# Forty page buffers, an in-place residual, one-operation one-hots and a node phase of 15 unequal groups in a one-core graph layer

### Which function is being tuned?

```python
m  = relu(edge_attr @ W1.T + W1_b)            # 200000 x 256 -> 200000 x 128
m  = relu(m @ W2.T + W2_b)
m  = m @ W3.T + W3_b
dh = segment_sum(m, src, num_segments=6250) / 30
h  = layernorm(x + dh, ln1_g, ln1_b)
h2 = layernorm(h + relu(h @ d1.T + d1_b) @ d2.T + d2_b, ln2_g, ln2_b)
out = layernorm(x + h2)                       # no gain and no bias
```

### Which lines change?

Six things change together.

- 40 page buffers instead of 20 and 18 place buffers instead of 12; two neighbouring buffers share one semaphore. `LOAD_LEAD` is as it was, and ScalarE's share of the loads is issued six steps ahead instead of three.
- `xb`, a second copy of x with `be2` added by VectorE in the edge loop, goes away; GpSimd adds `be2` to `x_sb` in place in the node phase, group by group.
- VectorE makes a page's one-hot in one operation of 128x256 instead of two of 128x128.
- The last rounds have 48, 36, 30, 29 blocks instead of 50, 40, 31, 22, and `FULL_PACE` is 4.0 instead of 3.75.
- Behind the last block the first 24 pages have their one-hots made by ScalarE and VectorE as 2 to 3; GpSimd helps from the 25th on.
- The node phase has 15 groups of 1, 2, 3, nine times 4, 3, 2, 2 columns instead of twelve of 4 and one of 1.

```diff
-GROUPS = -(-BUCKETS // TPB)
-CPP = GROUPS * TPB
+CPP = -(-BUCKETS // TPB) * TPB
+NODE_COLUMNS = (1, 2, 3) + (4,) * 9 + (3, 2, 2)
+GROUPS = len(NODE_COLUMNS)
+FIRST_COLUMN = [sum(NODE_COLUMNS[:g]) for g in range(GROUPS)]
...
-ROUNDS = (12, 24, 60, 85, 67, 50, 40, 31, 22)
+ROUNDS = (12, 24, 60, 85, 67, 48, 36, 30, 29)
...
-PAGE_SLOTS = 20
-PLACE_SLOTS = 12
+PAGE_SLOTS = 40
+PLACE_SLOTS = 18
...
+ACT_LOAD_LEAD = 6
...
-FULL_PACE = 3.75
-BE2_FROM = FIRST[-4] + 20
+FULL_PACE = 4.0
...
+TAIL_MAKERS = (BY_ACT, BY_DVE, BY_DVE, BY_ACT, BY_DVE)
...
-    if q >= FIRST_PAGE[LAST]:
+    if q >= BEFORE_TAIL + POOL_BUSY:
         return LAST_MAKERS[q % len(LAST_MAKERS)]
     if q >= BEFORE_TAIL:
-        return (BY_ACT, BY_DVE)[q % 2]
+        return TAIL_MAKERS[q % len(TAIL_MAKERS)]
...
-        xb = sb("xb", [P, CPP, H])
...
+            def add_be2(s):
+
+                after(pool, dh_x_made, s)
+                n, c = columns(s), FIRST_COLUMN[s.n]
+                nc.gpsimd.tensor_tensor(x_sb[:, c:c + n, :], x_sb[:, c:c + n, :], BE2.unsqueeze(1).to_broadcast([P, n, H]),
+                                        ALU.add).then_inc(xb_made[s.slot], 1)
+
             pool.wait_ge(row_made, 1)
-            pool.wait_ge(xb_ready, GROUPS)
             for s in steps(GROUPS, 2, HB):
                 if s.ahead(NORM3).exists(GROUPS) and not last(s.ahead(NORM3)):
                     third_input(pool, nc.gpsimd, s.ahead(NORM3))
                 if s.ahead(HB).exists(GROUPS):
                     add_d2b(s.ahead(HB))
+                    add_be2(s.ahead(HB))
...
-                for q in PAGES_AT.get(i + PLACE_LEAD + 1, []):
+                for q in PAGES_AT.get(i + ACT_LOAD_LEAD, []):
                     if loader(q) == BY_ACT:
                         load_page(act, ACTIVATION, q, page_starts, q == FIRST_LOAD_BY_ACT)
...
-            def make_hot_place(q, t):
-                if t == 0:
-                    used(dve, page_ready, q)
-                    until(dve, page_summed, q - PLACE_SLOTS + 1)
-                op = nc.vector.tensor_scalar(hot_place[q % PLACE_SLOTS][:, t, :], minus_iota[:],
-                                             page_in[q % PAGE_SLOTS][:, t, PLACE:PLACE + 1], None, ALU.is_equal)
-                if t == PAGE_TILES - 1:
-                    op.then_inc(places_by_dve, 1)
+            def make_hot_place(q):
+                loaded(dve, q)
+                until(dve, page_summed, q - PLACE_SLOTS + 1)
+                nc.vector.tensor_tensor(hot_place[q % PLACE_SLOTS], minus_iota[:].unsqueeze(1).to_broadcast([P, PAGE_TILES, P]),
+                                        page_in[q % PAGE_SLOTS][:, :, PLACE:PLACE + 1].to_broadcast([P, PAGE_TILES, P]),
+                                        ALU.is_equal).then_inc(places_by_dve, 1)
```

More of the change, by code:

```diff
@@ L32 @@
 BUCKETS = -(-NODES // P)
-GROUPS = -(-BUCKETS // TPB)
-CPP = GROUPS * TPB
+CPP = -(-BUCKETS // TPB) * TPB
+NODE_COLUMNS = (1, 2, 3) + (4,) * 9 + (3, 2, 2)
+GROUPS = len(NODE_COLUMNS)
+FIRST_COLUMN = [sum(NODE_COLUMNS[:g]) for g in range(GROUPS)]
+assert sum(NODE_COLUMNS) == BUCKETS and max(NODE_COLUMNS) <= TPB
 PADDED_NODES = P * CPP
@@ L161 @@
 TAIL_PAGES = 4
+POOL_BUSY = 24
 LAST = len(ROUNDS) - 1
@@ L399, in build @@
         pads_in = sems("pads_in", len(ROUNDS))
-        page_ready = sems("page_ready", PAGE_SLOTS)
+        page_ready = sems("page_ready", PAGE_SLOTS // 2)
         apart_made = sem("apart_made")
@@ L424, in build @@
         hb_ready = sems("hb_ready", 2)
-        xb_ready = sem("xb_ready")
+        xb_made = sems("xb_made", 2)
         row_made = sem("row_made")
@@ L435, in build @@
         EDGE_COLS = sum(WEIGHT_COLS[name] for name in ("w1", "b1", "w2", "b2"))
-        X_GROUPS = 2
-        X_DMAS = -(-GROUPS // X_GROUPS)
+        X_COLUMNS = 8
+        X_DMAS = -(-CPP // X_COLUMNS)
         EARLY_CONSTS, RANK_CONSTS, DVE_CONSTS = 4, 6, 11
@@ L441, in columns @@
         def columns(s):
-            return min(TPB, BUCKETS - s.n * TPB)
+            return NODE_COLUMNS[s.n]
         def last(s):
@@ L450, in third_input @@
             after(eng, normed_ready[1], s)
+            after(eng, xb_made, s)
             after(eng, y_made[2], s.ahead(-1))
@@ L457, in third_input @@
             apart(eng)
-            op.tensor_tensor(y[2][q][:, 0:n], scaled2[:, 0:n], xb[:, s.n * TPB:s.n * TPB + n, :], ALU.add).then_inc(y_made[2][q], 1)
+            op.tensor_tensor(y[2][q][:, 0:n], scaled2[:, 0:n], x_sb[:, FIRST_COLUMN[s.n]:FIRST_COLUMN[s.n] + n, :], ALU.add).then_inc(y_made[2][q], 1)
         def load_page(eng, kind, q, starts, first):
@@ L477, in load_page, with loaded @@
                           buffers[r][bass.ds(starts.pop(q), PAGE), :].rearrange("(p t) f -> p t f", t=PAGE_TILES)
-                          ).then_inc(page_ready[q % PAGE_SLOTS], 16)
+                          ).then_inc(page_ready[q % PAGE_SLOTS // 2], 16)
+        def loaded(eng, q):
+            eng.wait_ge(page_ready[q % PAGE_SLOTS // 2], (q // PAGE_SLOTS + 1) * 32)
         block = ctx.enter_context(nc.Block())
@@ L512, in load_node_weights, with load_x @@
                     "p (k f) -> p k f", f=H)).then_inc(node_weights_in, 16)
-            def load_x(first, count):
-                first, end = first * TPB, min(first + count, GROUPS) * TPB
+            def load_x(k):
+                first, end = k * X_COLUMNS, min((k + 1) * X_COLUMNS, CPP)
                 sp.dma_start(x_sb[:, first:end, :], x[:, first:end]).then_inc(x_all_in, 16)
@@ L533, in _ @@
                 if x_from <= i < x_from + 2 * X_DMAS and (i - x_from) % 2 == 0:
-                    load_x((i - x_from) // 2 * X_GROUPS, X_GROUPS)
+                    load_x((i - x_from) // 2)
             def store(s):
@@ L538, in store @@
                 n = columns(s)
-                sp.dma_start(out[:, s.n * TPB:s.n * TPB + n, :], normed[2][s.slot][:, 0:n]).then_inc(stored[s.slot], 16)
+                sp.dma_start(out[:, FIRST_COLUMN[s.n]:FIRST_COLUMN[s.n] + n, :], normed[2][s.slot][:, 0:n]).then_inc(stored[s.slot], 16)
             for s in steps(GROUPS, 2, 0):
@@ L581, in make_hot_place @@
             def make_hot_place(q):
-                used(pool, page_ready, q)
+                loaded(pool, q)
                 until(pool, page_summed, q - PLACE_SLOTS + 1)
@@ L587, in make_hot_place @@
                 op.then_inc(places_by_pool, 1)
-            for q in range(FIRST_PAGE[LAST], PAGES):
+            for q in range(BEFORE_TAIL, PAGES):
                 if maker(q) == BY_POOL:
@@ L619, in make_hot_place @@
                 k = n % 2
-                used(act, page_ready, q)
+                loaded(act, q)
                 until(act, places_by_act, n - 1)
@@ L761, in sum_page @@
             def sum_page(q):
-                used(pe, page_ready, q)
+                loaded(pe, q)
                 until(pe, (places_by_act, places_by_dve, places_by_pool)[maker(q)], made(maker(q), q + 1))
@@ L807, in turn_agg @@
                 for t in range(columns(s)):
-                    mm = nc.tensor.transpose(rank_ps[:, t, :], node_sums[:, s.n * TPB + t, 0:H], ident[:])
+                    mm = nc.tensor.transpose(rank_ps[:, t, :], node_sums[:, FIRST_COLUMN[s.n] + t, 0:H], ident[:])
                 mm.then_inc(agg_turned[s.slot], 1)
@@ L946, in take_slots @@
                 if r >= SLOT_RINGS:
-                    used(dve, page_ready, FIRST_PAGE[r - SLOT_RINGS + 1] - 1)
+                    loaded(dve, FIRST_PAGE[r - SLOT_RINGS + 1] - 1)
                 nc.vector.tensor_copy(slot_bucket_i[r % SLOT_RINGS][:], slot_bucket[:]).then_inc(dve_step, 1)
@@ L1011, in spread_b2 @@
                 nc.vector.tensor_copy(b2_rows[:], b2_sb[:, 0:1].to_broadcast([P, P])).then_inc(b2_made, 1)
[L1013 to L1020, removed]
             def take_h2(b):
@@ L1035, in _ @@
                 adds = list(PAGES_AT.get(i - 1, []))
-                hots = [(q, t) for q in PAGES_AT.get(i + PLACE_LEAD, []) if maker(q) == BY_DVE for t in range(PAGE_TILES)]
+                hots = [q for q in PAGES_AT.get(i + PLACE_LEAD, []) if maker(q) == BY_DVE]
                 ranking = 0 <= i + RANK_LEAD - 1 < BLOCKS
@@ L1042, in _ @@
                 elif hots:
-                    make_hot_place(*hots.pop(0))
+                    make_hot_place(hots.pop(0))
                 for q in adds[1:2]:
@@ L1083, in _ @@
                     count_hot(b)
[L1084 to L1087, removed]
+                for q in hots:
+                    make_hot_place(q)
             dve.wait_ge(node_weights_in, 32)
+            dve.wait_ge(x_all_in, 16 * X_DMAS)
             nc.vector.tensor_tensor(be1_d2b[:], BE1, D2B, ALU.add).then_inc(row_made, 1)
@@ L1111, in first_input @@
             def first_input(s):
-                q, c = s.slot, s.n * TPB
+                q, c = s.slot, FIRST_COLUMN[s.n]
                 after(dve, dh_done, s)
```

### Where does the old version spend its time?

How to read it: one execution, slowest core, us unless ns; L and a number is a source line. 1 busy time by engine, 2 the same in 40 slices (tenths; PEclk the granted TensorE clock), 3 DMA queues, 4 the chain that set the end, 5 groups by cost and what they waited for, 6 DMA issues and landing times. The chain is left out here.

```text
span 2267.1 us, 48514 instructions
## 1 busy us (share of the span) xinstructions
PE 1949.9 (86%) x11451; PEld 1434.6 (63%) x11451; DVE 1490.8 (66%) x5491; ACT 1409.1 (62%) x3464; POOL 1606.1 (71%) x1685
## 2 busy tenths in 40 slices
PE   7789887887887888788989899999999899898796
PEld 4466555555555556566666666666777667677575
DVE  8666655655555555566666776777777767675695
ACT  2177554455555555566666667767777676795497
POOL 5777777777777777777777777777777777744243
PEclk9999999999999999999999999999999999999998
DMA  9998877767777777778889889989999999986201
GB/s 273 294 271 260 252 219 231 208 199 228 226 226 237 214 223 220 232 242 261 263 245 285 258 262 298 281 273 342 305 294 277 311 310 280 325 233 179 62 20 39
DMA packets 349992, 547.62 MB, mean 242 GB/s; under 512 B 58448, under 2 KB 271824, under 8 KB 349712
## 3 DMA queue, kind: packets, MB, share of 16 engines
q1 hardware_dynamic: 241056, 233.09, 36.7%
q10 hardware_dynamic: 58608, 205.63, 29.6%
q0 software_dynamic: 50048, 105.80, 13.3%
HBM read 374.55 MB, written 169.74 MB: 240 GB/s over the span
## 5 line engine op out<-in xcount | busy, mean ns | idle before, releaser
L573 POOL DMA_INDIRECT bucket_rows<-rows_sb,dest x1564 | 1519.8, 972 | 494.8 <-issue 413.3
L766 PE MATMUL sum_ps<-pages_sb,places_sb 128*128 128x130 f32 x4856 | 722.7, 289 | 71.5 <-DVE node_sums L1004 56.3
L766 PEld LDWEIGHTS sum_ps<-pages_sb,places_sb 128*128 128x128 f32 x4856 | 644.0, 200 | 187.8 <-issue 185.4
L742 PE MATMUL h_ps<-edge_in,weights_sb 128*128 128x512 f32 x1564 | 760.3, 609 | 0.0
L613 ACT ACTIVATE h<-h_ps,weights_sb 128x512 f32<-128x512 f32 x391 | 268.2, 686 | 747.4 <-PE h_ps L742 746.3
L624 ACT ACTIVATE apart_sq<-iota_p,pages_sb 128x128 f32<-128x128 f32 x1884 | 640.1, 388 | 40.0 <-DMA pages_sb<-bucket_rows 29.0
L974 DVE TENSOR_REDUCE dest<-chosen 128x4 int32<-128x196 f32 x391 | 139.6, 357 | 592.8 <-DMA bucket_rows<-rows_sb,dest 588.2
L628 ACT ACTIVATE places_sb<-apart_sq,one 128x256 f32<-128x256 f32 x942 | 478.5, 508 | 30.6
L751 PE MATMUL h_ps<-weights_sb,h 128*128 128x128 f32 x3128 | 442.9, 288 | 27.5 <-DVE rows_sb L1025 25.8
L751 PEld LDWEIGHTS h_ps<-weights_sb,h 128*128 128x128 f32 x3128 | 406.2, 203 | 36.7 <-issue 27.3
L1004 DVE TENSOR_TENSOR node_sums<-node_sums,sum_ps 128x130 f32 x1214 | 349.1, 288 | 117.5 <-PE sum_ps L766 82.0
(11 more groups left out here) (103 smaller groups left out, 883.6 us busy)
## 6 DMA issues: line engine op xcount, KB each, us to landing
edge_in<-edges_t ACTq DMA_DIRECT2D x387, 512.0 KB
pages_sb<-bucket_rows SPq DMA_DIRECT2D x1194, 132.0 KB
bucket_rows<-zeros SPq DMA_DIRECT2D x450, 132.0 KB
bucket_rows<-rows_sb,dest POOLq DMA_INDIRECT x1564
x_sb<-x SPq DMA_DIRECT2D x6, 512.0 KB, 7.4
pages_sb<-bucket_rows ACTq DMA_DIRECT2D x20, 132.0 KB
edge_in<-edges_t SPq DMA_DIRECT2D x4, 512.0 KB
out<-places_sb SPq DMA_DIRECT2D x6, 256.0 KB, 2.0
```

What stands on the lines that cost most here:

```text
L573: pool.indirect_dma_start(buffers[round_of(b)], bass.IndirectOffsetOnAxis(ap=dest[b % ROW_SLOTS][:, t:t + 1], axis=0), edge_rows[b % ROW_S ...
L742: mm = nc.tensor.matmul(h1_ps[b % 2][:], w1_sb[:, k, :], edge_in[b % SLOTS][:, k, :], start=(k == 0), stop=(k == KC - 1))
L766: mm = nc.tensor.matmul(page_ps(q), hot_place[q % PLACE_SLOTS][:, t, :], page_in[q % PAGE_SLOTS][:, t, 0:SUMMED], start=(t == 0), stop=(t ...
```

### What were the times without the change?

| | before |
|---|---|
| time, median of 3 | 2261.13 us (2259.57 to 2263.43) |
| profiled execution, own time | 2268.82 us, span 2267.1 us |
| busy share of the span | PE 86%, POOL 71%, DVE 66%, ACT 62% |
| DMA over the span | 547.62 MB, mean 242 GB/s |
| granted TensorE clock, mean | 0.959 of full speed |

### What was expected?

The prediction took GpSimd's scatter to bound the edge loop, load latency into 20 buffers the page tail, and TensorE the node phase. Tail -36, loop +4, node phase -6 sum to -38 us: 2223 us, range 2204 to 2244.

### What happened to the run time?

Change in run time: -1.2%.

The changed kernel takes 2235.14 us (median; 2234.10 to 2238.62). The kernel before, run beside it, took 2262.28 us (2259.57 to 2267.57). The ratio is 0.988 (95% interval 0.9858 to 0.9901): 27 us faster. The traced execution of after took 2234.10 us, that of before 2268.82 us; a comparison of the two traces therefore shows 34.7 us, not 27.

What follows compares the result with a forecast made beforehand.

Steps and rivals of the forecast that it cites:

- The scatter paces the edge loop and stays as it is: Edge loop: GpSimd's scatter sets the pace at 1.27 us each; the last one still starts near 2017 us.
- The 4 us charged for 26 more pages inside the loop: Edge loop: 26 added pages bring 15 us of TensorE work, where it idles 17.6 us in 200; 4 us charged.
- The tail speeds up from 0.83 to 0.65 us a page and ends near 2091 us: Page tail: with 40 buffers about 0.65 us a page instead of 0.83; it ends near 2091 us, 36 us earlier.
- 5 us until pages land and 69 us for 106 pages: Page tail after the scatter ends: 5 us until pages land, then 106 pages at 0.65 us, 69 us.
- the 30 backlog pages: Page tail: about 30 pages of backlog remain behind the last block and are done as the scatter ends.
- The 59.1 us that it read as GpSimd waiting for pages: Page tail before the change: GpSimd sat 59.1 us waiting for pages to land, taken as a sign of load latency.
- the 20 buffers alone responsible: Page tail: the latency of loads into 20 buffers, not an engine, holds it at 0.83 us a page.
- Unequal node groups gain 6 us: Node phase: smaller first and last groups shorten ramps, two more steps cost some back; 6 us gained.
- GpSimd has room for the in-place addition: Node phase: TensorE is full at 40 of 40 us, GpSimd has 22 idle, so the in-place addition is free.
- The sum: Whole kernel: -36 for the tail, +4 for the loop, -6 for the node phase, together -38 us.

### Why was the prediction right in direction and range, and too large in size?

The main cause of the 27 us is the page tail, the stretch behind the last scatter in which the remaining pages are loaded and summed: it fell from 111.1 to 75.7 us in the traces, because the loads of the last pages no longer run dry. Two edits do this together. ScalarE's quarter of the loads is issued six steps ahead instead of three, and 40 buffers instead of 20 leave room for loads that far ahead: six steps are 24 pages. With the rounds and pace of before, and the other edits of the change in place, the 40 buffers without the longer lead gave a ratio of 0.9964 to the kernel before, the lead without the buffers 0.9986, both together 0.9915; the new rounds and pace took it to 0.988.

- **The scatter paces the edge loop and stays as it is: right.** 235 and 236 scatters in 300 us, before and after; the last one started at 2016.8 us before and 2014.2 us after. The 4 us charged for 26 more pages inside the loop did not appear in the trace. In runs of other variants the last scatter started at 2019.6 to 2020.6 us with the new rounds and at 2018.7 to 2021.4 us with the old ones: no cost of the denser page work can be seen. All six lie 1.9 to 4.6 us behind the kernel before, in one trace each, so a small cost of the other edits is not ruled out.
- **The tail speeds up from 0.83 to 0.65 us a page and ends near 2091 us: right in size, in part by luck, with the mechanism only half told.** It ended at 2089.9 us in the trace; TensorE ran at 0.56 us a page once it was going. The forecast gave 5 us until pages land and 69 us for 106 pages; from the last scatter's start to TensorE's next page it took 8.0 us, and from there to the node phase 67.7 us for 114 pages. Eight of the 30 backlog pages, forecast as done by then, were among the 114. Too short a wait, too slow a pace and a scatter that ended 2.6 us earlier nearly cancelled. The 59.1 us that it read as GpSimd waiting for pages hold one wait of 29.8 us in which TensorE was busy with backlog. The prediction held the 20 buffers alone responsible and passed over the edit to ScalarE's load lead. With the lead alone put back the kernel took 2249.9 us: 15 us of the 27 were gone, although all 40 buffers were there, and TensorE stalled for 5.58 us behind one pair of late loads. The trace of before had shown it: DMA engines running dry about every 13 us, the time of 16 pages, which is the period of ScalarE's loads. With the buffers alone put back to 20 the kernel took 2246.6 us, and SyncE's loads waited 14.4 us for free buffers instead of 0.7, so the buffers count as well. Of overlapping a DMA with compute, the Trainium skill, "DMA: Bandwidth & Descriptors", rules for kernel authors, says to issue it early and wait late. The trace of before agrees: ScalarE issued a pair of loads from 2057.98 us on and then stood waiting until 2061.87 us for a page of that pair.
- **Unequal node groups gain 6 us: wrong.** The phase took 139.2 us before and 142.5 us after in the two traces. With the old groups alone put back the kernel ran at a ratio of 0.9884 against 0.988, which is no difference. In five other runs with the new groups the phase took 139.7 to 140.2 us; the surplus of the changed kernel's trace lies in the last 20 us, where the granted clock was 0.59 against 0.76 in one of these runs. The step that failed is the belief that shorter ramps outweigh two more steps. Steps into which 3 and 2 columns entered were 8.8 and 8.5 us long, and steps of four columns 8.7 to 8.8: the small groups made the phase behind the last group's entry about 2.5 us shorter and put that entry about 2.5 us later.
- **GpSimd has room for the in-place addition: supported, not isolated.** The kernel with the old 13 groups and this addition has a node phase of 139.8 us against 139.2 us without it, one trace each, so it cost little.
- **The sum: 38 us forecast, 27.1 measured.** The durations came from one traced execution of 2268.8 us, but were subtracted from the median of 2261.1 us. Between the traces the gain is 34.7 us, between the medians 27.1 us; that is 7.6 us of the miss. The node phase adds 9.3 (-6 forecast, +3.3 traced, most of it the lower clock at its end), the tail 0.6, and the loop gives 6.6 back (+4 forecast, -2.6 traced): 10.9 us in all.
- **The rounds and pace were worth about 8 us, much less than 26 pages at the old 0.83 us.** With the tail at TensorE's pace 26 pages are 14 us, and 10.1 us of that turned into a new wait of TensorE before the last round's pages are there. It still had eight pages of backlog, about 4 us of work (an estimate: 8 at 0.555 us). VectorE, which takes its work in a fixed order, stood for 9.9 us before the one-hot of a page of the last round and did not add the sums that TensorE needed out of the way. No run tried another order.

The one-operation one-hots, the 18 place buffers and the tail's order of makers were in all runs and were not tried alone. Together with the load lead, the in-place addition and the new node groups they came to a ratio of 0.9986 (0.997 to 1.0003), so without the buffers and the rounds all of these gave between nothing and 7 us. What they give beside the buffers stays open.

### What carries over to other kernels?

When several queues feed one ordered stream, as SyncE's and ScalarE's did here, the one that issues late can hold up the whole stream; look for the period of the stalls and ask which queue has that period. More buffers and an earlier issue were worth little one at a time here: buffers leave room for loads in flight, and only the issue fills them. An engine that prepares later pages in a fixed order can hold up earlier ones, as VectorE did; look at what each engine's next operation waits for, not only at the releaser named. In a software pipeline like this one, a small group does not shorten a step while a larger group is in another stage of it.

### What did the runs show of the hardware?

In these traces a VectorE operation with two operands from SBUF stands still while GpSimd works on SBUF. All 49 calls of one line in the kernel before (min/median/max in ns), and then two sets of four calls, without and with a GpSimd operation beside them:

```profile
L1122 DVE SCALAR_TENSOR_TENSOR rows_sb<-bcast,counts,places_sb x49: 336/347/1426, 2131.5 to 2223.1; 128x128 f32<-128x128 f32 x49
```

```profile
2152.58 1.14 DVE L1122 SCALAR_TENSOR_TENSOR rows_sb<-bcast,counts,places_sb 128x128 f32<-128x128 f32 x4
...
2161.81 2.17 DVE L1122 SCALAR_TENSOR_TENSOR rows_sb<-bcast,counts,places_sb 128x128 f32<-128x128 f32 x4
2162.47 1.37 POOL L453 TENSOR_TENSOR pages_sb<-pages_sb,bcast 128x512 f32<-128x512 f32 x1 [16.76 <-ACT pages_sb L691]
```

Four calls took 1.14 us with GpSimd idle and 2.17 us with GpSimd's multiplication by a row beside them; the longest single call took 1.43 us, about as long as one GpSimd operation (1.37 us). The Trainium skill, "SBUF — State Buffer", who interferes with whom, says that a VectorE instruction with two SBUF inputs contends with a GpSimd instruction that reads SBUF, because its second input comes through a read interface that the two engines share. The trace agrees, with 2.17 us against 1.14. In the changed kernel four such calls took 2.90 us, from 2111.36 us on, beside three GpSimd operations, the last of them the in-place addition. So an addition moved from VectorE's edge loop to GpSimd's idle time is not free for VectorE even there.

TensorE also pays for the new gap: between 2020 and 2030 us, behind 10 us of idleness, its granted clock is 0.59 of full speed on the mean (full is 2.4 GHz, the lower level 1.2). The first ten pages took 7.75 us, 0.78 each; later ones took 0.55, at a granted clock of 1.00.
